# Attention edge scores of a graph network: destination blocks of 128 nodes in three accumulating products, 816 columns, four columns per DVE pass

### What does this kernel compute?

```python
xl = (x @ Wl + bl).reshape(n_nodes, H, C)
xr = (x @ Wr + br).reshape(n_nodes, H, C)
e = jax.nn.leaky_relu(xl[src] + xr[dst], 0.2)
alpha = jnp.einsum('ehc,hc->eh', e, att)
m = jax.ops.segment_max(alpha, dst, num_segments=n_nodes)
a = jnp.exp(alpha - m[dst])
denom = jax.ops.segment_sum(a, dst, num_segments=n_nodes)
a = a / (denom[dst] + 1e-16)
out = jax.ops.segment_sum(a[:, :, None] * xl[src], dst, num_segments=n_nodes).mean(axis=1) + bias
...
h = jax.nn.relu(gatv2_layer(x, src, dst, W1l, b1l, W1r, b1r, att1, bias1, n))
h = jax.nn.relu(gatv2_layer(h, src, dst, W2l, b2l, W2r, b2r, att2, bias2, n))
```

### Which lines change?

Blocks have 128 nodes. The three parts of a block lie side by side in the free dimension of `parts` and take three matmuls that accumulate, with the same one-hot matrix as weights. With 25 blocks, 32 extra columns are enough: 816 columns, 34 turns of 24. A DVE pass takes four columns, in two accumulators of four PSUM banks each; the reduction writes the scores in place, without the copy. Gathers fill three slots of eight columns. The positions within a block are stored as one byte, plus one. Before the loop, all nodes are transposed first; then all source rows are made and stored, then the parts, which are split from PSUM straight into their place in SBUF, and then the self scores, as two accumulating products. Removed lines of some length are left out below; they stand in the listing above.

```diff
-WR = 42
+WR = P
 ZC = D + 2
 ZH = H * ZC
 TR = ZH + D
 KC = 12
-XC = 80
+XC = 32
...
-    loc, locb = t.sb("loc", [CR, CQ, CE]), t.sb("locb", [CR, CQ, CE], bf16)
+    loc, locb = t.sb("loc", [CR, CQ, CE]), t.sb("locb", [CR, CQ, CE], u8)
...
-        c.link(v.tensor_scalar(g.third[:, :], part[:, :], 1.0 / 3.0, -1.0 / 3.0, ALU.mult, ALU.add))
-        c.link(v.tensor_scalar(g.third[:, :], g.third[:, :], WHOLE, -WHOLE, ALU.add, ALU.add))
+        c.mark(v.tensor_scalar(g.node_lane[:, :], part[:, :], 1.0, None, ALU.add))
...
-        c.link(v.tensor_scalar(locb[:, :, :], loc[:, :, :], 200.0, None, ALU.min))
+        c.link(v.tensor_scalar(locb[:, :, :], loc[:, :, :], 200.0, 1.0, ALU.min, ALU.add))
...
-    G = 2
-    NG = KC // G
-    SLOTS = 4
-    KS = 2 * KC // SLOTS
+    G, SLOTS, TB = 4, 3, 3
+    TURN = 2 * KC
+    NG = TURN // G
+    KS = TURN // SLOTS
     GS = KS // G
+    batches = [range(b, min(b + 4, NB)) for b in range(0, NB, 4)]
...
-        rows, near = s.sb("rows_p", [P, SLOTS, KS, TR]), s.sb("near", [3 * WR, KC * CE], bf16)
-        parts = s.sb("parts_r", [3 * WR, NWR, ZH], bf16)
-        locs, hot = s.sb("locs", [3 * WR, 2, KC * CE], bf16), s.sb("hot_t", [3 * WR, 2, KC * CE], bf16)
-        lz, sc = s.sb("lz", [P, 2, G, ZH]), s.sb("sc", [P, 2, KC, H])
-        tab = s.sb("tab_rows", [P, 2, ZH])
-        xT, x3 = s.sb("xT", [D + 1, 2, P]), s.sb("x3", [P, 2, 3, ZH], bf16)
-
...
-        psZ = s.ps("psZ", [P, 4, G, 512])
...
+        psZ = s.ps("psZ", [P, 2, G, 512])
...
+        share = lambda n, e: (n + 1 - e) // 2
+        spread = hT[0:D, :].rearrange("d (p b) -> d p b", b=NB)
...
+        def turned_rows(t):
+            lo, hi = batches[t].start, batches[t].stop
+            return spread[:, :, lo:hi], psZ[0:D, 1, t % 4, 0:(hi - lo) * P].rearrange("d (b p) -> d p b", p=P)
...
+                for w in range(NWR):
+                    sp.wait_ge(tab_by[w % 2], w // 2 + 1)
+                    sp.dma_start(g.node_rows[w * WR:(w + 1) * WR, 0:ZH], tab[:, w % TB, :]).then_inc(tab_put[w % TB], 16)
...
-                    store(i, 3, False)
...
                     pool.sem_inc(stored[k], 16)
+                    pool.sem_inc(used[k], 1)
                 pool.wait_ge(put, 16)
-                for k in range(2):
-                    pool.wait_ge(tab_put[k], 16 * ((NB + 1 - k) // 2))
+                for k in range(TB):
+                    pool.wait_ge(tab_put[k], 16 * ((NWR + TB - 1 - k) // TB))
...
+                pe.sem_inc(made, NG)
+                for t, bs in enumerate(batches):
+                    if t >= 4:
+                        copied(hT_by, t - 3)
+                    for b in bs:
+                        last = pe.transpose(psZ[0:D, 1, t % 4, (b - bs.start) * P:(b - bs.start + 1) * P], h[:, b, :], g.ident[:, :])
+                    last.then_inc(n_turned, 1)
+                copied(hT_by, len(batches))
+                pe.wait_ge(padded, 1)
+                for w in range(NWR):
+                    if w >= 4:
+                        copied(tab_by, w - 3)
+                    pe.matmul(psZ[:, 0, w % 4, 0:ZH], hT[:, w * WR:(w + 1) * WR], flat(g.wA[:, :, :]),
+                              start=True, stop=True).then_inc(n_source, 1)
+                for w in range(NWR):
+                    if w >= 4:
+                        pe.wait_ge(n_split, w - 3)
+                    pe.matmul(psZ[:, 1, w % 4, 0:ZH], hT[:, w * WR:(w + 1) * WR], flat(g.wB[:, :, :]),
+                              start=True, stop=True).then_inc(n_dest, 1)
+                copied(tab_by, NWR)
+                for t, bs in enumerate(batches):
+                    if t == 1:
+                        pe.wait_ge(n_split, NWR)
+                    if t >= 2:
+                        pe.wait_ge(self_done, t - 1)
+                    for b in bs:
+                        out = psZ[:, t % 2, b - bs.start, 0:ZH]
+                        pe.matmul(out, hT[:, b:NR:NB], flat(g.wA[:, :, :]), start=True, stop=False)
+                        last = pe.matmul(out, hT[:, b:NR:NB], flat(g.wB[:, :, :]), start=False, stop=True)
+                    last.then_inc(self_made, 1)
+                pe.wait_ge(self_done, len(batches))
+                pe.sem_inc(prod, 2)
                 with pe.Fori(0, NK // 2) as i:
-                    for n in range(2 * NG):
-                        k, m = divmod(n, NG)
+                    for n in range(NG):
+                        k, m = divmod(n, KC // G)
                         if m == 0:
                             at = pick((i * 2 + k) * KC)
                             pe.wait_ge(hot_made, i * 2 + k + 3)
                         pe.wait_ge(prod, grp(i, n))
                         for j in range(G):
                             col = m * G + j
-                            last = pe.matmul(psZ[:, n % 4, j, 0:ZH], hot[:, k, col * CE:(col + 1) * CE], parts[:, bass.ds(at[col], 1), :].rearrange("p o c -> p (o c)"),
-                                             start=True, stop=True)
+                            for q in range(3):
+                                last = pe.matmul(psZ[:, n % 2, j, 0:ZH], hot[:, k, col * CE:(col + 1) * CE],
+                                                 parts[:, bass.ds(at[col], 1), q, :].rearrange("p o c -> p (o c)"),
+                                                 start=q == 0, stop=q == 2)
                         last.then_inc(made, 1)
...
+                for t in range(0, len(batches), 2):
+                    act.wait_ge(n_turned, t + 1)
+                    act.activation(*turned_rows(t), ACT.Copy).then_inc(hT_by[0], 1)
+                for w in range(0, NWR, 2):
+                    act.wait_ge(n_source, w + 1)
+                    if w >= TB:
+                        act.wait_ge(tab_put[w % TB], 16 * (w // TB))
+                    act.activation(tab[:, w % TB, :], psZ[:, 0, w % 4, 0:ZH], ACT.Copy).then_inc(tab_by[0], 1)
+
+                def high(w):
+                    act.wait_ge(n_dest, w + 1)
+                    act.activation(parts[:, w, 0, :], psZ[:, 1, w % 4, 0:ZH], ACT.Copy).then_inc(n_high, 1)
+
+                high(0)
+                for w in range(NWR):
+                    if w + 1 < NWR:
+                        high(w + 1)
+                    act.wait_ge(n_rest, w + 1)
+                    act.activation(parts[:, w, 1, :], psZ[:, 1, w % 4, 0:ZH], ACT.Copy).then_inc(n_mid, 1)
...
-                        act.wait_ge(made, i * (2 * NG) + (k + 1) * NG)
+                        act.wait_ge(made, i * NG + (k + 1) * (KC // G))
...
+                for t in range(1, len(batches), 2):
+                    v.wait_ge(n_turned, t + 1)
+                    v.tensor_copy(*turned_rows(t)).then_inc(hT_by[1], 1)
+                for w in range(1, NWR, 2):
+                    v.wait_ge(n_source, w + 1)
+                    if w >= TB:
+                        v.wait_ge(tab_put[w % TB], 16 * (w // TB))
+                    v.tensor_copy(tab[:, w % TB, :], psZ[:, 0, w % 4, 0:ZH]).then_inc(tab_by[1], 1)
...
+                def rest(w):
+                    here = psZ[:, 1, w % 4, 0:ZH]
+                    v.wait_ge(n_high, w + 1)
+                    v.tensor_tensor(here, here, parts[:, w, 0, :], ALU.subtract).then_inc(n_rest, 1)
+
+                rest(0)
+                for w in range(NWR):
+                    if w + 1 < NWR:
+                        rest(w + 1)
+                    v.wait_ge(n_mid, w + 1)
+                    v.tensor_tensor(parts[:, w, 2, :], psZ[:, 1, w % 4, 0:ZH], parts[:, w, 1, :], ALU.subtract).then_inc(n_split, 1)
...
+                def weigh(out, src, n):
+                    return v.scalar_tensor_tensor(out, src, 0.0, att.unsqueeze(1).to_broadcast([P, n, ZH]), ALU.max, ALU.mult)
+
+                for t in range(len(batches) + 1):
+                    if t < len(batches):
+                        n = len(batches[t])
+                        v.wait_ge(self_made, t + 1)
+                        if t >= 2:
+                            v.wait_ge(self_red, t - 1)
+                        weigh(lz[:, t % 2, 0:n, :], psZ[:, t % 2, 0:n, 0:ZH], n).then_inc(self_done, 1)
+                    if t >= 1:
+                        q, n = t - 1, len(batches[t - 1])
+                        v.wait_ge(self_done, q + 1)
+                        v.tensor_reduce(selfs[:, batches[q].start:batches[q].stop, :], lz[:, q % 2, 0:n, :].rearrange("p g (h c) -> p g h c", c=ZC),
+                                        X, ALU.add).then_inc(self_red, 1)
...
+                def add(i, n):
+                    slot, at = divmod(n, GS)
+                    here = psZ[:, n % 2, :, 0:ZH]
+                    v.wait_ge(made, grp(i, n) + NG)
+                    if at == 0:
+                        v.wait_ge(got[slot], i * (16 * KS) + 16 * KS)
+                    v.tensor_tensor(here, here, rows[:, slot, at * G:(at + 1) * G, 0:ZH], ALU.add).then_inc(added, 1)
+
+                def reduce(i, n):
+                    v.wait_ge(prod, grp(i, n) + 2)
```

(115 more changed lines are left out.)

40 lines of the change are left out of this document (7 added, 33 removed).

### What did one profiled run look like?

The page is one execution under the profiler, slowest core; times in us unless marked ns, Lnnn a source line. Parts: engine busy times, 40 slices in busy tenths (PEclk is TensorE's granted clock), DMA queues, the critical chain, the costliest instruction groups (busy, mean ns, idle before and its releaser), DMA issues. The chain is left out here.

```text
span 9131.8 us, 98887 instructions
## 1 busy us (share of the span) xinstructions
PE 3777.9 (41%) x23548; PEld 3008.4 (33%) x23549; DVE 5137.9 (56%) x8969; ACT 2371.7 (26%) x3645; POOL 3754.4 (41%) x4305
## 2 busy tenths in 40 slices
PE   5545555550005772444444242222249522222196
PEld 2445454440005771333333210000048300000196
DVE  4334444448772112444444468888856588888675
ACT  4223333321271221333333221111112111111121
POOL 3444444420011005444544236666625166666261
PEclk8555555555556885666666555555579555555596
DMA  7445454559655772222222367666645466667462
GB/s 286 129 134 159 134 155 140 153 159 243 218 207 135 252 244 67 80 80 77 84 80 81 43 178 184 184 183 183 173 99 132 127 183 185 183 185 184 108 140 68
DMA packets 1531967, 1374.85 MB, mean 151 GB/s; under 512 B 1286109, under 2 KB 1333843, under 8 KB 1518946
## 3 DMA queue, kind: packets, MB, share of 16 engines
q1 hardware_dynamic: 954978, 721.31, 26.4%
q0 software_dynamic: 174752, 462.75, 19.3%
q10 hardware_dynamic: 402144, 189.78, 7.6%
HBM read 1005.11 MB, written 367.27 MB: 150 GB/s over the span
## 5 line engine op out<-in xcount | busy, mean ns | idle before, releaser
L2359 POOL DMA_INDIRECT rows_p<-node_rows,stage_i x1728 | 1638.7, 948 | 1082.9 <-issue 841.4
L2390 PE MATMUL psZ<-parts_r,hot_t 126*128 x1728 | 629.3, 468 | 1939.4 <-issue 950.0
L819 DVE SCALAR_TENSOR_TENSOR pair_run<-pair_run,same_c,psP 128x64 f32<-128x64 f32 x1568 | 440.1, 281 | 1064.9 <-remote 799.7
L2390 PEld LDWEIGHTS psZ<-parts_r,hot_t 126*128 126x128 bf16 x1728 | 180.2, 104 | 2389.5 <-issue 2368.7
L2447 DVE TENSOR_TENSOR psZ<-psZ,rows_p 128x660 f32<-128x660 f32 x864 | 724.7, 846 | 354.8 <-issue 240.6
L749 PE MATMUL psP<-window,pair_hot 128*128 x3136 | 726.5, 415 | 477.7 <-issue 343.3
L749 PEld LDWEIGHTS psP<-window,pair_hot 128*128 128x128 f32 x3136 | 695.3, 327 | 522.6 <-issue 522.4
L259 POOL DMA_INDIRECT rows_s<-hpx,stage_i x784 | 749.1, 955 | 264.7 <-issue 242.7
L259 POOL DMA_INDIRECT both<-table,stage_i x784 | 742.8, 947 | 264.0 <-issue 242.6
L2454 DVE SCALAR_TENSOR_TENSOR lz<-psZ,att 128x660 f32<-128x660 f32 x864 | 723.5, 837 | 90.6 <-issue 67.1
L2460 DVE TENSOR_REDUCE sc<-lz 128x10 f32<-128x660 f32 x864 | 712.1, 831 | 57.7 <-issue 42.9
(11 more groups left out here) (529 smaller groups left out, 7684.6 us busy)
## 6 DMA issues: line engine op xcount, KB each, us to landing
tile<-adj SPq DMA_DIRECT2D x168, 781.2 KB, 5.2
x_src<-rows_p SPq DMA_DIRECT2D x288, 192.0 KB
xs<-x_src SPq DMA_DIRECT2D x432, 128.0 KB
locs<-loc_rows SPq DMA_DIRECT2D x144, 378.0 KB
hpx<-stage ACTq DMA_DIRECT2D x25, 2048.0 KB
window<-hpx SPq DMA_DIRECT2D x196, 256.0 KB
dst_runs<-pair_run SPq DMA_DIRECT2D x28, 1792.0 KB
eaT<-in_ea SPq DMA_DIRECT2D x28, 1792.0 KB
```

The costliest lines, as they stand in the source:

```text
L819: v.scalar_tensor_tensor(run[:, k, at, :], run[:, k, at - 1, :] if at else run[:, 1 - k, PC - 1, :], same[:, k, at:at + 1], psP[:, n % 2, ...
L2359: pool.indirect_dma_start(rows[:, k, j, :], None, g.node_rows, bass.IndirectOffsetOnAxis(stage[:, k, j:j + 1], 0)).then_inc(got[k], 16)
L2390: last = pe.matmul(psZ[:, n % 4, j, 0:ZH], hot[:, k, col * CE:(col + 1) * CE], parts[:, bass.ds(at[col], 1), :].rearrange("p o c -> p (o c)"),
```

### How long did it take before?

| what | value |
|---|---|
| time, median of 3 runs | 9128.18 us (9117.58 to 9129.89) |
| the profiled execution's own time | 9133.37 us |
| its span in the profile | 9131.8 us |
| DVE busy | 5137.9 us (56%) |
| TensorE matmul busy | 3777.9 us (41%) |
| GpSimd busy | 3754.4 us (41%) |
| ScalarE busy | 2371.7 us (26%) |
| traffic over the span | 1374.85 MB, mean 151 GB/s |

### Faster or slower?

New time over old: 1.0109, so slower.

| what | before | after |
|---|---|---|
| time, median | 9118.39 us (9110.45 to 9146.86, 10 runs) | 9222.36 us (9198.23 to 9241.46, 9 runs) |
| ratio after to before | | 1.0109, 95% interval 1.0095 to 1.0122 |
| span of the profiled execution | 9131.8 us | 9216.6 us |

The account below looks back on a forecast made before the run. The prediction took the gathers' 30.2 us a turn as the loop's floor, allowing 31.3. Savings of 180 us in the loop and 35 us ahead of it, in two layers, sum to 430 us, so 8700 us, range 8590 to 8860.

Parts of the forecast that it names:

- The step that failed: Edge-stage loop: the gathers' 30.2 us a turn becomes the floor, with 31.3 us allowed for a turn.
- 180 shorter: Edge-stage loop: 34 turns of 31.3 us make 1064 us, about 180 us less per layer.
- twelve products, forecast at 3.6 us: TensorE in the loop: at 0.30 us each, a group's twelve products end in about 3.6 us.
- a DVE group took 4.3 us as assumed: DVE in the loop: 4.3 us of work covers a group's twelve products through two accumulators.
- The floor of 30.2 us: GpSimd in the loop: a gather starts every 1.26 us where nothing stalls, 30.2 us a turn.
- The sentence on how the time could be longer: Loop: products don't overlap, a group costs 6.4 us, a turn 38.4, the kernel about 9185 us; slower given 0.05.
- 35 us forecast: Stage start to first add: 100 to 105 us instead of 139, so 35 us saved per layer.
- some 50 us sooner: Ahead of the loop: source rows are finished first, so gathers start some 50 us sooner.
- The estimate of 100 to 105 us: Stage start to first add: destination parts and self scores still precede the adds, the trip through memory goes; 139 us before.
- two accumulators being enough: Loop: through two accumulators, 4.3 us of DVE work just covers twelve products of about 3.6 us.

### Why was the prediction wrong?

**The main cause: beside running gathers TensorE's products and the signals that they are done come late, and the change triples the products.** The step that failed is the one that set a turn of the loop at 31.3 us: the gathers' own 30.2 us as the floor, and only 1.1 us above it for everything that stalls. A turn took 37.3 us (34.5 before), so the loop became 24 us longer in each layer instead of 180 shorter. The sizes beside that step were right where nothing is late: twelve products, forecast at 3.6 us, ended in 3.48 us at a granted clock of 0.50 and in 1.86 at 1.00; a DVE group took 4.3 us as assumed; and by their recorded ends the products were covered by DVE's work at every add but the loop's first. What was not foreseen is the wait for TensorE's signal. In the first layer DVE stood more than 3 us before 52 of 204 adds, 6.7 us on average, although the products that it needed had ended some 10 us earlier. In one such case they ended at 5808.79, the trace records their signal at 5818.84, and the add started at 5818.86. In the same stretches later products come singly, 0.75 to 1.4 us apart. DVE then frees its slot late, and the gathers stop for some 5 us.
- That the gathers do it: with the gathers left out, and the tripled products kept, a turn took 26.2 us, DVE was busy for 881 of 887 us, no product and no signal came late, and the kernel took 0.9244 of the time before.
- That the count of products adds to the loss: with one product a column a turn took 34.9 us and the kernel 0.9907 of the time before; with three products of a third of the width, so no more columns streamed than by the one, 37.4 us and 1.0101, as with the change itself (1.0109). Streaming time is thereby no cause. The store beside the gathers is none either: without it a turn took 37.6 us.
- How much each is: of the 6.0 us by which a turn missed its forecast, 2.4 go with the two more products a column. The other 3.6 stay with one product, where DVE still stood more than 3 us before 43 of 204 adds. The floor of 30.2 us assumed that nothing slows beside gathers; no run with gathers went under 34.5.

**The warning stood in the profile.** The prediction put the 4.3 us between the gathers' 30.2 and the 34.5 of a turn down to DVE's drains, copies and pauses and to waits for slots, and expected half the instructions and no copies to take most of it away. But the trace of before has 38 adds in the first layer that start over 1 us late, 93 us in all, although their products had ended and their rows had landed. It also has register operations of up to 700 ns where 46 is usual: 6 of 864 over 300 ns in the first layer (167 of 2448 after the change). TensorE's 950 us of "issue" idle at the product's line says less: a pair of products that runs in step, 0.73 us long and 2.25 us after the last, has 1.52 us of it too. The sentence on how the time could be longer named products that don't overlap, 6.4 us a group and about 9185 us: near the measured 9222, by the wrong way. Products did overlap: in 168 of the 204 groups of the first layer each started within 0.6 us of the last.

**Ahead of the loop: 35 us forecast, 5 found.** The gathers did start early, 34 us after the stage's start instead of 94 (forecast: some 50 us sooner). That cost part of the gain: with the gathers left out this stretch took 120.1 us, not 134.5. In 5264 to 5276 the parts of one block took 1.1 us; then, with gathers under way for some 15 us, blocks came 5 to 6 us apart; after the first 24 gathers, the last issued at 5292.38, they came 0.7 us apart again (5298.30, 5299.00). Rows of the timeline after the change:

```profile
5276.44 0.45 ACT L2427 ACTIVATE parts_r<-psZ 128x330 bf16<-128x330 f32 x1 [0.32 <-issue]
...
5284.07 0.45 ACT L2427 ACTIVATE parts_r<-psZ 128x330 bf16<-128x330 f32 x1 [4.81 <-issue]
...
5289.93 0.45 ACT L2427 ACTIVATE parts_r<-psZ 128x330 bf16<-128x330 f32 x1 [5.08 <-issue]
...
5299.00 0.44 ACT L2427 ACTIVATE parts_r<-psZ 128x330 bf16<-128x330 f32 x1
```

This is straight-line code, so the loop's jumps are not the reason. The self scores then take from 5302.5 to 5360, with no gather running, bound by TensorE: two products for each of 25 blocks, 2 x 32.7 us of busy time that partly overlap, where DVE is busy for 18 us (six multiplies and six reductions, 9.2 + 9.1 us) and waits 37.4 us for TensorE. The estimate of 100 to 105 us did not size this part by itself; even without the gathers' part of the loss it was 15 to 20 us too low.

**After the loop: 31 us lost a layer, not forecast at all.** The prediction looked at 32 extra columns instead of 80 only as two turns fewer. They are also the rows of the merge's second product. Alternating with products of 128 rows it made both slower, 488 and 483 ns instead of 295 and 291, and the granted clock stayed at 0.50 (the lower of the two levels, 1.2 GHz) instead of a mean of 0.85. The clock is not the whole of it: at 0.50 in both, one product followed another by 0.69 us with 32 rows and by 0.43 us with 80. Padding back to 80 rows with zeros restored 296 and 293 ns, gave back 61 of the 62 us of the two stretches in the trace, and took the ratio from 1.0109 to 1.0064, about 41 us. The Trainium skill, "TensorEngine Tiling (Array Packing)", section "Tiling Modes", says that a change of tiling mode drains TensorE, and it lists modes with 32 rows. The rows agree in kind: the weight loads sit idle for 8.8 and 9.8 us in all ahead of the 140 loads, 0.0 and 1.3 with the 80 rows of before. No row names a mode.

**What was right:** 34 turns, half the DVE passes in the loop, less DVE and GpSimd work (4865 for 5138 us and 3653 for 3754 us over the span), and two accumulators being enough, as the run without gathers shows. It was right about work and wrong about what the loop waits for.

**What stays open:** what holds back instructions and signals beside gathers, and whether the products themselves or only the signals of their end are late. The Trainium skill, "Runtime: NRT & Kernel Launch", section "Instruction fetch mechanics", has each engine's sequencer fetch 16 KiB blocks through its own DMA queue, at a cost that it calls mostly hidden. One of the profile's two instruction queues agrees in size (31 packets, 0.51 MB, so 16 KB each; the other has packets of mostly 8 KB), but neither has a packet between 5383 and 6632 us, while the slow stretches recur all through. So a block fetch in these two queues is not it; the profile does not say which engines they serve. Whether the descriptors that GpSimd makes, their traffic, or something else does it, was not tried.

### What carries over to other kernels?

Beside a long run of indirect gathers, count instructions of every engine as well as busy time: an engine with room in its busy share can still be the one that everything waits for. Here splitting one product into three cost 2.4 us a turn by the number of instructions, not by the columns streamed. Before a large restructuring, look in the trace of before for stretched register operations while gathers run, and for instructions that start late although all that they need has ended; if they are there, changes that cut instructions are safer than changes that cut work at the price of more of them. And a size that falls out of a change (32 rows for 80) may sit in a product elsewhere: follow it to all its uses, and try padding before accepting the smaller one.

### What did the hardware show unexpectedly?

- While gathers were issued every 1.25 us without a break, engines that take no part in the gathers became slow, mostly some 12 to 40 us into the run: a TensorE product every 0.75 to 1.4 us, a 0.20-us ScalarE copy every 1.4 us, register operations of 46 ns up to 1394. TensorE's signal that a group of products was done was recorded some 10 us after the products' modelled end; without gathers it came within 0.1 us, each of 204 times. The rate recovered within microseconds of a pause in the gathers (25 copies in 2.44 us).
- Float32 products of 32 rows alternating with 128 took 488 and 483 ns, those of 80 rows with 128 took 295 and 291; 48 rows of zeros gave back 61 us of the two stretches in the trace, about 41 us of the kernel's time.
